# Four small matmuls of a dense layer moved around the last outer product of a recommendation tower

### What is the reference?

```python
e = jnp.stack([tbl_0[ids[:, 0]], ..., tbl_38[ids[:, 38]]], axis=1)      # (512, 39, 16)

def _cin_layer(X0, Xi, W, b):
    Wr = W.reshape(H, F0_, Fi)                                          # H = 128
    return jnp.einsum('hjk,bjd,bkd->bhd', Wr, X0, Xi) + b[None, :, None]

for W, b in Ws:                                                         # three layers
    Xi = _cin_layer(X0, Xi, W, b)
    res.append(Xi.sum(axis=2))
z = jnp.concatenate(res, axis=1)                                        # (512, 384)
h = jnp.concatenate([z, dense_ctx], axis=1)                             # (512, 400)
h = jnp.maximum(h @ W_top1 + b_top1, 0.0)                               # 400 -> 512
h = jnp.maximum(h @ W_top2 + b_top2, 0.0)                               # 512 -> 256
y = h @ W_top3                                                          # 256 -> 1
```

### What was edited?

Three of the four context matmuls (m = 0, 1, 2) stand in front of the last outer product instead of behind it. The fourth (m = 3) takes their place right behind the outer product; it was behind the third layer. One of the four matmuls of chunk 1 (m = 3) leaves the place behind the third layer's first matmul and stands where the fourth context matmul was, behind the third layer. No matmul is added or taken away, and each accumulator gets the same terms.

```diff
             for m in range(4):
                 if m != 1:
                     free_after(NG - 1, TAIL + max(m - 1, 0))
                 top1(m, 0, x_sum0, start=True)
+            for m in range(3):
+                top1(m, None, ctx_sb[:, :])
             free_after(NG - 1, TAIL + 3)
             outer_product(NG - 1, 1, TG - 1, last_outer)
-            for m in range(3):
-                top1(m, None, ctx_sb[:, :])
+            top1(3, None, ctx_sb[:, :])
             free_after(NG - 1, TAIL + 4)
             pe.wait_ge(s_w2, 16)
             pe.wait_ge(s_outer_sb, NG * TG)
...
                 if n == 0:
-                    for m in range(4):
+                    for m in range(3):
                         top1(m, 1, outer[:, NF, :])
...
-            top1(3, None, ctx_sb[:, :])
+            top1(3, 1, outer[:, NF, :])
             pe.wait_ge(s_z, 2)
```

### What does the profiler show before the change?

One profiled execution on the slowest core, in us unless ns is written; L12 is line 12 of the kernel. 1 busy time (PEld: TensorE's weight loads), 2 busy tenths in 40 slices (PEclk: granted clock), 3 DMA queues, 4 the chain that ended last, 5 costly groups with the idle time before them and its releaser, 6 DMA issues.

```text
span 670.7 us, 11748 instructions
## 1 busy us (share of the span) xinstructions
PE 638.6 (95%) x2502; PEld 459.0 (68%) x2502; DVE 545.9 (81%) x1357; ACT 483.7 (72%) x1695; POOL 404.0 (60%) x490
## 2 busy tenths in 40 slices
PE   0599999999999999999999999999999999998998
PEld 0257777777777777777777777777777777663563
DVE  2568989898888889898989898988888898996441
ACT  0356878787878787777878787878787877886341
POOL 6788877767768594958585858677673611114120
PEclk9999999999999999999999999999999999998899
DMA  7565232213141404040403122231313001500000
GB/s 215 122 154 127 54 92 74 64 35 104 18 118 14 123 11 124 8 128 6 122 12 98 37 69 67 45 90 30 108 18 116 6 1 24 218 1 0 0 1 0
DMA packets 66834, 44.52 MB, mean 66 GB/s; under 512 B 47457, under 2 KB 50401, under 8 KB 66546
## 3 DMA queue, kind: packets, MB, share of 16 engines
q1 hardware_dynamic: 61682, 42.85, 22.1%
q0 software_dynamic: 5120, 1.32, 2.7%
HBM read 40.89 MB, written 1.94 MB: 64 GB/s over the span
## 4 chain that ended last, share of the span: by engine, by line
PE 55%; issue 20%; POOL 20%; SPq 2%; DMA 1%; DVE 1%; ACT 0%; POOLq 0%; DVEq 0%
PE y L482 12%; PE y L483 12%; PE y L484 12%; PE ps_x L469 8%; POOL rows L787 7%; POOL xb L682 6%; PE y L490 3%; POOL halves L801 3%; POOL fold L805 2%; PE y L556 2%; POOL x L810 2%; PE y L537 2%; PE y L577 1%; PE y L566 1%; PE y L567 1%
## 5 line engine op out<-in xcount | busy, mean ns | idle before, releaser
L623 ACT ACTIVATE y<-y,embs 128x128 f32<-128x128 f32 x1286 | 351.6, 354 | 69.8 <-PE y L484 68.0
L482 PE MATMUL y<-w_hi,x_hi 128*128 128x512 f32 (+1 forms) x640 | 301.5, 471 | 2.7 <-issue 1.6
L716 DVE SCALAR_TENSOR_TENSOR acc<-y,embs,acc 128x128 f32<-128x128 f32 x954 | 270.2, 344 | 15.8 <-PE y L484 0.5
L725 DVE TENSOR_TENSOR acc<-y,acc 128x512 f32<-128x512 f32 x322 | 221.9, 690 | 48.1 <-ACT y L623 32.9
L483 PE MATMUL y<-w_lo,x_hi 128*128 128x512 f32 (+1 forms) x640 | 247.6, 387 | 0.0
L484 PE MATMUL y<-w_hi,x_lo 128*128 128x512 f32 (+1 forms) x640 | 246.5, 385 | 0.0
L787 POOL DMA_INDIRECT rows<-in_table,idx x160 | 153.8, 961 | 55.7 <-issue 40.7
L482 PEld LDWEIGHTS y<-w_hi,x_hi 128*128 128x128 f32 x640 | 120.2, 188 | 56.0 <-issue 11.3
L483 PEld LDWEIGHTS y<-w_lo,x_hi 128*128 128x128 f32 x640 | 120.5, 188 | 44.1 <-issue 21.9
L801 POOL TENSOR_TENSOR halves<-acc 128x256 f32<-128x256 f32 x64 | 47.3, 739 | 148.2 <-DVE acc L716 135.0
L484 PEld LDWEIGHTS y<-w_hi,x_lo 128*128 128x128 f32 x640 | 120.2, 188 | 23.9
(11 more groups left out here) (59 smaller groups left out, 225.8 us busy)
## 6 DMA issues: line engine op xcount, KB each, us to landing
xb<-xt SPq DMA_DIRECT2D x112, 234.0 KB
xa<-xt SPq DMA_DIRECT2D x16, 234.0 KB
rows<-in_table,idx POOLq DMA_INDIRECT x160
outer<-in_w SPq DMA_DIRECT2D x1, 2496.0 KB, 13.1
xb<-in_w SPq DMA_DIRECT2D x1, 2496.0 KB, 9.9
embd<-embs SPq DMA_DIRECT2D x128, 10.0 KB, 1.8
xt<-rows SPq DMA_DIRECT2D x80, 20.0 KB, 1.6
emb_t<-xt SPq DMA_DIRECT2D x16, 78.0 KB
```

The lines of the kernel that those rows point to most:

```text
L482: nc.tensor.matmul(o[:, 0:n], hi, w_hi[:, c], start=True, stop=False)
L623: last = nc.scalar.mul(to[:, c], ps[:, c], embs[:, par, t, f:f + 1])
L716: nc.vector.scalar_tensor_tensor(out=a[:, c], in0=ps[:, c], scalar=embs[:, par, t, f:f + 1], in1=a[:, c], op0=ALU.mult, op1=ALU.add).then_ ...
L725: nc.vector.tensor_tensor(a[:, 0:n], ps[:, 0:n], a[:, 0:n], ALU.add).then_inc(s_chain, 1)
```

### How fast was the old version?

| what | value |
|---|---|
| device time, median of 3 runs | 673.31 us (672.57 to 674.13) |
| the profiled execution: time, span | 672.52 us, 670.7 us |
| TensorE busy (matmul) | 638.6 us, 95% of the span |
| VectorE, ScalarE, GpSimd busy | 545.9, 483.7, 404.0 us |
| mean granted TensorE clock of the core | 0.992 |

### What happened to the run time?

Change in run time: -0.75%.

| | kernel before | kernel after |
|---|---|---|
| device time, median of 9 runs each | 673.04 us (671.26 to 675.07) | 668.41 us (664.66 to 670.10) |
| the profiled execution: time, span | 672.52 us, 670.7 us | 666.01 us, 664.1 us |
| mean granted clock of the profiled execution | 0.992 | 1.000 |
| TensorE busy (matmul) | 638.6 us | 633.3 us |

The ratio of after to before is 0.9925, with a 95% interval of 0.9902 to 0.9948: faster by 0.75% (some 5.0 us), or 4.6 us by the difference of the medians. The times of after are not all alike, and they go with the run's mean clock: 664.66 and 666.01 us at 1.000, five runs from 668.10 to 668.90 us at 0.995, two of 669.72 and 670.10 us at 0.992. The profiled execution is one of the two at 1.000, so its trace shows the change at its best and not the median.

The account below looks back on a forecast made before the run. TensorE was taken to bound the kernel, but for 2.45 us idle. Savings of 8.0 us if the clock holds, 4.4 us if it falls, up to 6 us if it returns sooner; 5.3 us taken between: 668.0 us, range 664.6 to 670.2.

Parts of the forecast that it names:

- the three matmuls fit the idle stretch and the outer product starts when it did: Before the last outer product: three context matmuls, 2.6 us at full clock, go into 2.45 us idle; start stays about 613.7.
- 8.0 us are saved if the clock holds: From outer product to third layer: five matmuls take 4.3 us from 614.4, fp32r matmuls start at 618.7; 665.3 us total.
- the case in which the clock falls: Behind the outer product: clock returns near 620.9, fp32r matmuls start at 622.3; 4.4 us saved, 668.9 us.
- the clock slightly more likely still falls: Around the last outer product: half clock held slightly likelier than full, 668.9 us; up to 6 us saved if it returns sooner.
- three cases: For the tail: clock holds, 8.0 us saved; clock falls, 4.4 us; clock returns sooner, up to 6 us; 5.3 us taken.
- a half clock might last into the third layer: Strongest way to a slower time: half clock to about 635 us costs 5 us against 3.5 saved, 675 us; slower: 0.02.
- 16-row matmuls may not hold the clock up: Before the third layer: clock stayed half during three 16-row matmuls, rose some 4.8 us after the first 128-row one behind them.
- the likelier case: Clock still falls at the last outer product and returns near 620.9: 4.4 us saved, 668.9 us.
- VectorE's splits cause no new wait: Before the third layer: splits run from 615.96 at 0.83 us each, two by 617.6, so TensorE gets no new wait.
- what moves behind the third layer costs nothing: Behind the third layer: matmuls are exchanged one for one, so the move costs nothing there.

### Why was the prediction right, and where the gain came from?

**The main cause.** The change saved 4.6 us (673.04 to 668.41 us) in two parts. TensorE used to idle 2.45 us for the last operand from GpSimd and now does three matmuls there. And its clock, which was at half for 10.2 us behind that stretch in the profiled run before, is low for less time or not at all. The kernel before had a mean clock of 0.990 to 0.995 in all 28 runs in which it was timed again beside the experiments; two of nine runs of the changed kernel are at 1.000.

Two kernels with a clock that stays up in the profiled tail give the first part: the kernel before with its idle stretch filled and every 16-row matmul there replaced by a 128-row one took 668.09 us, the changed kernel with its three front matmuls on 128 rows 665.64 us. The difference, 2.45 us, is what moving the work into the idle stretch is worth by the medians. The two were timed beside different runs of the kernel before (673.03 and 672.72 us), and by their ratios to it (0.9922 and 0.9895) the difference is 1.8 us; from the first chunk-0 matmul to the end of their profiles it is 2.3 us (57.5 and 55.3 us). The low clock then cost the kernel before 673.0 - 668.1 = 4.9 us and still costs the changed kernel 668.4 - 665.6 = 2.8 us at the median; the 2.1 us between them are the second part, or 3.2 us by the ratios. So each part is some 2 to 3 us, and these runs do not divide them more finely.

**That the three matmuls fit the idle stretch and the outer product starts when it did.** Nearly right. They take 2.8 us from the start of the first to the start of the outer product, where the prediction had 2.6 us and 2.45 us were idle; each change between a 16-row and a 128-row matmul adds about 0.1 us. The outer product starts 6.30 us after the first chunk-0 matmul instead of 6.04, so TensorE and no longer GpSimd now sets its start, 0.26 us later.

**That 8.0 us are saved if the clock holds.** Right in size. The prediction's own positions for the first fp32r matmul (626.2 before, 618.7 after) give 7.5 us and not 8.0, as 626.16 is where that matmul's record starts, inside the record of the matmul in front of it. The same half microsecond stands between its positions and its 4.4 us for the case in which the clock falls (626.2 less 622.3 is 3.9). Measured, the stretch from the outer product to that matmul shrank by 7.6 us (12.5 to 4.9), and the tail by 7.7 us (63.1 to 55.4) in the profiled execution, whose clock held. In device time the two runs at full clock took 664.66 and 666.01 us, around the 665.3 us that was given for this case.

**That the clock slightly more likely still falls, for 668.9 us, or less where it returns sooner.** Right: seven of nine runs have a mean clock below 1.000, and the median is 668.41 us beside the forecast 668.0 us. The prediction had the clock at half for 6.5 us in this case. A mean clock of 0.995, which five of the nine runs have, is by an estimate 6.7 us at half clock in a span of 666.6 us. The forecast itself was a value chosen between three cases, so that the median came within 0.4 us of it is in part luck. No trace shows those seven runs, so that their clock was low at the outer product is argued. It is argued from their times, 2.8 to 4.8 us above the mean of the two at full clock, and from the version with the front matmuls on 128 rows, in which the slow runs are gone; its two runs at 0.997, of which the profiled one had its low clock at 32 to 36 us, took only some 0.7 us more than its three at 1.000. The kernel with the same three matmuls in front and no other change (667.38 us at the median) shows such a fall, from 615.4 to 618.8 us, but with a wait of 0.61 us beside it that the changed kernel lacks.

**That a half clock might last into the third layer, for 675 us.** This did not occur: no run of the changed kernel took over 670.10 us.

**That 16-row matmuls may not hold the clock up.** This was a guess from one stretch, and the step on which the likelier case stood. Four results now bear it out. On 128 rows in front of the outer product, the changed kernel took 665.64 us instead of 668.41. On 128 rows behind it, with the idle stretch kept, the kernel before took 669.30 us instead of 672.72, and its clock was back by 618 us in the profile, where the kernel before had it back between 624 and 626 us. With the idle stretch filled by 128-row matmuls and three 16-row matmuls left behind the outer product, three runs of six took some 2.2 us more than the other three, and in the profiled one the clock fell near 619 us; with those three widened too, no run of five took over 668.40 us. And with three of them put behind the third layer, the clock fell near 652.7 us although TensorE was busy without a break. One limit stays: the widened matmuls also have other operand values and fewer of the changes of row count, with their 0.1 us each, around them, and no run separates these from the number of rows. What the prediction missed is that one term of its sum is not one number: whether the clock falls, and for how long, differs between executions of one kernel, and that goes with the range of 5.4 us that was measured.

**That VectorE's splits cause no new wait.** Right: the splits, which make the operands of the third layer's fp32r matmuls, run back to back for 11.9 us now instead of 6.6 us, and TensorE shows no wait for them.

**That what moves behind the third layer costs nothing.** Right. From the first fp32r matmul to the end of the span it was 44.5 us before and is 44.2 us after. The rest of the swap gains nothing that the runs can tell: without it the kernel took 667.38 us, ratio to before 0.9922 (0.9904 to 0.9940), beside 0.9925 (0.9902 to 0.9948) of the whole change, with a wait of 0.61 us for ScalarE's copy of the outer product in its place.

On variation, the Trainium skill says in "TensorE: Matmul & The Clock Gate", section "What's actually happening", that the activity monitor behind the clock is free-running and does not start with the kernel, so that the same kernel shows different amounts of cold work in different runs. The runs vary as it says, with mean clocks of 1.000, 0.995 and 0.992 in nine runs of the kernel after; what makes one run differ from the next, no run here shows.

### What carries over to other kernels?

When a wait of a few microseconds on TensorE is followed by slow matmuls, price the clock as well as the wait: here the wait was 2.45 us and the low clock behind it cost 4.9 us. Independent matmuls moved into the wait save about their own time even if they use few rows; to save the clock too, the runs here speak for 128-row ones next to the wait, and for not putting several with few rows in a row, even behind a long stretch of full ones. And one profile is not the median when the clock is in play: read the mean clock of every timed run beside its time.

### What did the runs show of the hardware?

- A fp32 matmul with 16 rows takes as long as one with 128 rows (0.86 us from start to start at full clock, 1.71 us at half), but the clock fell behind three of them in a row with TensorE busy throughout (1.00 at 651, 0.50 at 653 us). A second kernel shows the same near 619 us, in the profile of one of the slower three of its six runs. The Trainium skill, in "TensorE: Matmul & The Clock Gate", section "HAM oscillation — how this bites in real kernels", ties the fall to waits between bursts of matmuls. The idle stretch of 2.44 us here, shorter than the waits of that section, was followed by a clock of 0.51, a fall behind a wait as in that section; the falls at 652.7 and 619 us came without one, and there the measurement decides.
- One such matmul between 128-row ones did not lower the clock in the profiles of the kernels that had one behind the third layer: in the kernel before it started at 655.00 us, and the granted clock is 1.00 from 655 to 660 us.
- Behind the idle stretch, the clock stayed at half for 3.4 us when 128-row matmuls followed (614.0 to 617.4 us) and for 10.2 us when three 16-row ones came first (614.4 to 624.6 us).
- The clock can also be low at the start of a kernel: in one profiled execution it was 0.56 and 0.59 from 32 to 36 us and 1.00 in the tail, so a run's mean clock alone does not say where it was low.
- Three matmuls added to fill an idle stretch made a kernel 0.7% faster (ratio 0.9931; 668.97 against 673.03 us by the medians), with everything else in place; part of that is the clock, which was low for less time (mean 1.000 or 0.997, where the kernel before had 0.990 or 0.992 beside it).
